# Expert tiles: second weights in two transfers, input pairs from ScalarE's queue, zero fill from the sync engine

## What was changed

The zero fills of `xs` (four transfers of 3036 KB) are issued by the sync engine behind its first loads, and no longer by ScalarE. The second weights of a tile are loaded as a transfer of 80 rows and one of 8, so that a tile's weight semaphore counts 48. Input pairs are issued by ScalarE: four pairs before its first tile, then pair j + 8 in step j, for even j.

```diff
+EVEN = 80
+AHEAD = 8
...
+            sp.wait_ge(zrow_ready, 2)
+            group = XTILES // 4
+            for n in range(4):
+                sp.dma_start(xs[n * group * P:(n + 1) * group * P, :].rearrange("(j p) c -> p j c", p=P),
+                             zrow[:, :].unsqueeze(1).broadcast_to([P, group, XW])).then_inc(xs_zero, 16)
...
-                sp.dma_start(w2[r], t["w2"][bass.ds(e * IH, IH), :]).then_inc(w_tile[r], 16)
-
-            def load_x(j):
-
-                r = j % XRING
-                for n in (j - XRING, j + 1 - XRING):
-                    if n >= 0:
-                        sp.wait_ge(o_sent[n % ORING], 16 * (n // ORING) + 16)
-                sp.dma_start(xg[:, r:r + 2, :], xs[j * P:(j + 2) * P, :].rearrange("(r p) c -> p r c", p=P)
-                             ).then_inc(x_pair[r // 2], 16)
+                sp.dma_start(w2[r][0:EVEN], t["w2"][bass.ds(e * IH, EVEN), :]).then_inc(w_tile[r], 16)
+                sp.dma_start(w2[r][EVEN:IH], t["w2"][bass.ds(e * IH + EVEN, IH - EVEN), :]).then_inc(w_tile[r], 16)
 
             for j in range(RING):
                 load_weights(j)
-            for b in range(2):
-                sp.wait_ge(xs_sent[b], 16 * TT * K3 // 2)
-            for j in range(0, RING - 2, 2):
-                load_x(j)
-            for j in range(RING, MAXTILES + 2):
-                if j < MAXTILES:
-                    load_weights(j)
-                if j % 2 == 0:
-                    load_x(j - 2)
+            for j in range(RING, MAXTILES):
+                load_weights(j)
...
             def down3(j, r, lap):
-                pe.wait_ge(w_tile[r], 32 * lap + 32)
+                pe.wait_ge(w_tile[r], 48 * lap + 48)
...
             exp_euk(0)
-            act.wait_ge(zrow_ready, 2)
-            group = XTILES // 4
-            for n in range(4):
-                act.dma_start(xs[n * group * P:(n + 1) * group * P, :].rearrange("(j p) c -> p j c", p=P),
-                              zrow[:, :].unsqueeze(1).broadcast_to([P, group, XW])).then_inc(xs_zero, 16)
-
...
             def split_tile(j, r, lap):
 
-                act.wait_ge(w_tile[r], 32 * lap + 32)
+                act.wait_ge(w_tile[r], 48 * lap + 48)
...
+            def load_x(j):
+
+                r = j % XRING
+                for n in (j - XRING, j + 1 - XRING):
+                    if n >= 0:
+                        act.wait_ge(o_sent[n % ORING], 16 * (n // ORING) + 16)
+                act.dma_start(xg[:, r:r + 2, :], xs[j * P:(j + 2) * P, :].rearrange("(r p) c -> p r c", p=P)
+                              ).then_inc(x_pair[r // 2], 16)
+
             def tile_step(j, r, lap):
 
                 static = isinstance(j, int)
                 if not static or j + 1 < MAXTILES:
                     split_tile(j + 1, (r + 1) % RING, lap + (r + 1) // RING)
+                if j % 2 == 0 and j + AHEAD < MAXTILES:
+                    load_x(j + AHEAD)
...
+            for b in range(2):
+                act.wait_ge(xs_sent[b], 16 * TT * K3 // 2)
+            for j in range(0, AHEAD, 2):
+                load_x(j)
             split_tile(0, 0, 0)
```

## The program it belongs to

```python
gu = x @ se_gate_up_w.T                       # shared expert, computed for all tokens
shared = jax.nn.silu(gu[:, :I_sh]) * gu[:, I_sh:] @ se_down_w.T
shared = shared * jax.nn.sigmoid(x @ shared_gate_w.T)
probs = jax.nn.softmax((x @ gate_w.T).astype(jnp.float32), axis=-1)
weights, sel = jax.lax.top_k(probs, 4)
cw = jnp.zeros((M, E)).at[jnp.arange(M)[:, None], sel].add(weights)
def step(acc, ews):                           # for each of the 60 experts
    w13_e, w2_e, cw_e = ews
    gu_e = x @ w13_e.T
    h = jax.nn.silu(gu_e[:, :176]) * gu_e[:, 176:]
    return (acc + cw_e[:, None] * (h @ w2_e.T), None)
```

## Baseline

| what | value |
|---|---|
| time, median of 3 runs (range) | 718.1 us (712.44 to 721.27) |
| profiled execution | 718.51 us |
| its span | 716.7 us |
| PE busy | 583.7 us (81%) |
| VectorE (DVE) busy | 540.6 us (75%) |
| GpSimd (POOL) busy | 362.5 us (51%) |
| ScalarE (ACT) busy | 267.0 us (37%) |
| first scatter to `xs` of the chain starts | about 408 us |
| first input pair issued | 435.82 us |
| share of "DMA arena<-xs" in the chain that ended last | 13% of the span |
| sync engine's queue, packet time | 37.4% of 16 engines |

### One profiled run, no edit

How to read it: one execution, slowest core, us unless ns; L and a number is a source line. 1 busy time by engine, 2 the same in 40 slices (tenths; PEclk the granted TensorE clock), 3 DMA queues, 4 the chain that set the end, 5 groups by cost and what they waited for, 6 DMA issues and landing times. The chain is left out here.

```text
span 716.7 us, 9813 instructions
## 1 busy us (share of the span) xinstructions
PE 583.7 (81%) x2549; PEld 423.5 (59%) x2564; DVE 540.6 (75%) x984; ACT 267.0 (37%) x558; POOL 362.5 (51%) x339
## 2 busy tenths in 40 slices
PE   0675689959988997899989997988889889889980
PEld 0455233437766665455564466877778778777770
DVE  5999899987999986499968214767666777676738
ACT  5020400053322325222233124656555656666620
POOL 3530375442766633298801771656555566565530
PEclk9996699989999997799979998999999999999995
DMA  8990011111101110001030852998888889998625
GB/s 289 342 313 1 0 30 29 30 51 38 45 27 39 44 44 1 15 30 44 16 132 8 266 179 77 288 273 262 269 258 250 265 274 280 273 279 250 187 99 196
DMA packets 62313, 103.78 MB, mean 145 GB/s; under 512 B 9126, under 2 KB 34539, under 8 KB 62137
## 3 DMA queue, kind: packets, MB, share of 16 engines
q1 hardware_dynamic: 44521, 82.24, 37.4%
q10 hardware_dynamic: 11840, 12.44, 5.5%
q0 software_dynamic: 5904, 8.56, 3.6%
HBM read 81.18 MB, written 29.74 MB: 155 GB/s over the span
## 5 line engine op out<-in xcount | busy, mean ns | idle before, releaser
L986 POOL DMA_INDIRECT y_out<-scanbuf,arena x91 | 145.8, 1602 | 111.2 <-ACT scanbuf L848 79.0
L1347 DVE TENSOR_TENSOR w_lo<-arena,w_hi 128x704 fp32r<-128x704 f32 x91 | 81.2, 893 | 39.1 <-ACT w_hi L830 39.0
L1061 DVE TENSOR_TENSOR_SCAN scanbuf<-decay,arena 128x256 f32<-128x256 f32 (+1 forms) x128 | 109.1, 907 | 0.0
L830 ACT CAST w_hi<-arena 128x704 fp32r<-128x704 f32 x91 | 71.2, 782 | 0.0
L632 PE MATMUL ps_acc<-w_hi,xg_hi 128*128 128x352 f32 x182 | 67.7, 372 | 0.6 <-DVE xg_lo L1350 0.6
L619 PE MATMUL ps_acc<-ident,arena 128*128 128x128 f32 x182 | 37.8, 291 | 32.3 <-DMA arena<-xs 31.7
L632 PE MATMUL ps_acc<-w_lo,xg_hi 128*128 128x352 f32 x182 | 59.7, 328 | 0.0
L632 PE MATMUL ps_acc<-w_hi,xg_lo 128*128 128x352 f32 x182 | 59.6, 327 | 0.0
L464 PE MATMUL ps_acc<-work,wring 128*128 128x512 f32 x128 | 57.6, 594 | 0.5 <-issue 0.5
L1076 DVE RECIPROCAL scanbuf<-scanbuf 128x256 f32<-128x256 f32 x32 | 55.8, 1745 | 0.6
L650 PE MATMUL ps_w<-arena,hT 88*128 88x256 f32 x184 | 47.3, 379 | 0.6 <-issue 0.6
(11 more groups left out here) (208 smaller groups left out, 1367.4 us busy)
## 6 DMA issues: line engine op xcount, KB each, us to landing
arena<-in_w SPq DMA_DIRECT2D x91, 352.0 KB
arena<-in_w SPq DMA_DIRECT2D x91, 176.0 KB
xs<-zrow ACTq DMA_DIRECT2D x4, 3036.0 KB, 21.9
arena<-xs SPq DMA_DIRECT2D x46, 264.0 KB, 4.9
wring<-in_w_l SPq DMA_DIRECT2D x11, 384.0 KB, 3.1
arena<-y_out SPq DMA_DIRECT2D x8, 512.0 KB, 6.9
wring<-in_w_l SPq DMA_DIRECT2D x10, 256.0 KB, 2.7
arena<-in_w_sh SPq DMA_DIRECT2D x1, 2304.0 KB, 9.2
```

The costliest lines, as they stand in the source:

```text
L830: nc.scalar.copy(w13_hi[:, r % 2, :], w13[r]).then_inc(wt_hi, 1)
L986: nc.gpsimd.indirect_dma_start(y_out, bass.IndirectOffsetOnAxis(ap=xg[:, j % XRING, C:C + 1].bitcast(I32), axis=0), o3[:, j % ORING, :], N ...
L1061: v.tensor_tensor_scan(out, dec, seg(src, s), 0.0, ALU.mult, ALU.add).then_inc(scan_step, 1)
L1347: v.tensor_tensor(w13_lo[:, r % 2, :], w13[r], w13_hi[:, r % 2, :].bitcast(F32), ALU.subtract).then_inc(wt_lo, 1)
```

## Timing with the edit

Change in run time: -2.6%.

The kernel after takes 698.62 us (median of 4 runs, 695.58 to 700.07) against 719.29 us before (median of 4 runs, 712.44 to 721.27): a ratio of 0.9736, 95% interval 0.9684 to 0.9788, so 20.7 us less. The profiled execution has a span of 696.7 us against 716.7 us.

A forecast was written before the change was run, and what follows sets the result against it. The prediction took unevenly loaded DMA transfers to bound the expert tiles: some 0.3 us off each of 83 tiles, 25 us at most, counted as 20, so 718.1 - 20 = 698 us, range 685 to 714 us.

The forecast's parts named there:

- The failed step: Expert tiles: a transfer limit with uneven load, DMA engines busy 0.86 to 0.92 on average; even filling saves 20 us.
- the input loads remove the same waits: Expert tiles: input loads, no longer behind 528 KB of weights per tile in one queue, add no further gain.
- The uneven deal of 88 rows: Second weights: 88 rows don't divide by 16 engines, 80 do; some engines may be full while the mean is near 0.9.
- The wrong aside: Weight loads in the expert tiles: the extra issues cost only sync engine time that is spare; no size given.
- The floor of 2.40 to 2.45 us per tile: Expert tiles: time per tile with DMA engines filled evenly, share times time, about what the matmul engine needs.
- The rival: Expert tiles: ScalarE held half a microsecond at each of 46 issues, 741 us without the balance gain; slower, chance 0.07.
- Moving the zero fills off ScalarE brings nothing: Kernel start: sigmoids follow the fills, but ScalarE's next piece comes only at 73.98 us, after 30.41 us waiting for VectorE.

## Afterwards

### Why the prediction was right, and where its reasons were not

The forecast was 698 us, 20 us less, from one mechanism: rows of the second weights that fall unevenly on the DMA engines. The time came out at 698.6 us. The number held; its explanation holds for at most about half of it, and only once another limit was gone. That the number fitted so closely is in part luck.

**Main cause.** Two limits lay one behind the other, and the change moved both. The first was the lead of the input pairs, the time from their issue to their use: they were issued behind weights that waited for PE and landed 5.1 us later, and PE waited 20.3 us for the 29 pairs of 160 us, 0.7 us each. By these numbers PE wanted a pair some 4.4 us after its issue, an estimate, or 1.6 tiles of 2.76 us. Issued four tiles earlier, from ScalarE's queue and with the second weights in one transfer, the kernel took 707.0 us against 718.1 us, a ratio of 0.9861 (that kernel has the fills on the sync engine too). With the same lead given in the kernel before from the sync engine's own queue, and nothing else changed, it took 713.5 us against 723.6 us on the same chip, a ratio of 0.9889. The second limit was how fast the weights come, seen only when the first was gone: ScalarE then waited 35.0 of 160 us for weights, and going on to 80 and 8 rows brought the ratio from 0.9861 to 0.9736, 1.3% (the two intervals leave about 0.5 to 2.0%).

**The failed step: which limit came first.** The prediction read the mean DMA share near 0.9 as full engines, gave the whole gain to the even split, and said that the input loads remove the same waits. The split alone, in the kernel before, made it slower: 726.0 us against 718.1 us, with the wait for input pairs unchanged (19.9 us against 20.3 us in 160 us). A share of 0.9 with a late issue is no proof that transfers are the limit. A hint was in sight: PE's idle time ended with input pairs, not with weights, and the sync engine waited 36.6 of 160 us for PE before it issued weights.

**The uneven deal of 88 rows, a supposition of the prediction, holds as a mechanism.** With the cut moved from row 80 to row 86, same bytes and same number of transfers, the kernel took 934 us (one run) instead of 698.6 us. The Trainium skill says how rows are dealt, in "DMA: Bandwidth & Descriptors", section "Why a DMA increments its semaphore by 16 and not by 1": the transfer goes over the largest number of engines, at most 16, that divides the slowest dimension of both its sides, the lowest-numbered ones first. By that, 88 rows use 11 engines, 80 use 16, 8 use 8, 86 use 2 and 2 use 2. The traces agree as to how many: against 88 rows in one transfer, the kernel with 80 and 8 has 1183 more packets under 512 B (10309 against 9126), 13 for each of 91 tiles, and 24 - 11 is 13; with 86 and 2 it has 7 fewer per tile, and 4 - 11 is -7. Which of the 16 engines are used, no row here shows.

How much of the second half belongs to the deal stays open. Two transfers of 44 rows use 11 engines each (11 small packets per tile more than one transfer of 88, and 22 - 11 is 11), and by that rule the same ones, so the fullest engine gets the same rows as with one transfer. They took 703.5 us, between the 707.0 us of one transfer and the 698.6 us of 80 and 8, and their interval (0.9731 to 0.9828) overlaps both. If the 3.5 us are real, then by that rule they come from the number of transfers and not from the deal.

**The wrong aside: the extra weight issues cost sync time that it has spare.** Before, the sync engine waited for PE 36.6 of 160 us, so it had some. The third issue used all of it: after, it waits for nothing, sends a tile's loads every 2.37 us where nothing holds it and 2.50 us on average, and is itself on the chain of waits. One more issue per tile, with the same bytes, took the ratio to the kernel before from 0.9736 to 1.0498, 0.0762 of 718 us or about 55 us. The same cost is the likely reason why the split alone was slower: its wait for PE fell from 36.6 to 2.1 us, and the input pairs, issued behind one more issue per tile, left PE waiting as before. The profiled execution shows only 2.0 of the 8 us, so this is not shown in full.

**The floor of 2.40 to 2.45 us per tile,** which the prediction took from DMA share times time, was near: 2.50 us was reached, 0.26 us less than before. Here lies the luck. With the waits for input pairs gone, what PE works per tile (2.35 us) and what the sync engine needs to issue a tile's loads (2.37 us) lie at nearly the same figure, so any reasoning that puts the floor of a tile near PE's own work comes out near 20 us, whichever limit it takes to be the first.

**The rival, ScalarE held at each of its new issues for half a microsecond (741 us),** didn't come. An issue takes 0.37 to 0.38 us between its casts in the stage, and none of PE's waits is put down to it; the fills' 24 us were the hold of four transfers of 3036 KB.

**Moving the zero fills off ScalarE brings nothing,** as forecast: its sigmoids ran 22.5 us sooner, what follows them 0.3 us. No run moved the fills alone; this is read from the profiles.

### What to carry to other kernels

When a load ends an engine's wait, look at when it was issued before asking how fast it moves: a short lead behind a gated queue looks like a full memory system. Deal rows in multiples of the number of DMA engines, but count the issuing engine's time for each transfer that this adds; here one issue more per tile (64, 16 and 8 rows) cost some 8% of the program's time against 80 and 8 rows (ratios to the kernel before of 1.0498 and 0.9736). When a change joins two remedies, each may be worth nothing, or less, without the other: here the split was 1.1% slower alone and 1.2 to 1.3% faster behind the longer lead.

### What the runs showed of the hardware that was not expected

- Cutting 88 rows at 86 instead of 80 made the program 34% longer (934.06 us against 698.62 us), at a mean DMA share of 0.42 to 0.49, and held the issuing engine up to 4.5 us at an issue.
- The count of packets under 512 B follows the number of engines that a transfer is dealt over. Against 88 rows in one transfer it moved by 29 per tile for 64, 16 and 8 rows, 13 for 80 and 8, 11 for 44 and 44, and -7 for 86 and 2, just as the engines by the deal above, 40, 24, 22 and 4 against 11.
- An issue's time on the sync engine differed from transfer to transfer: by median 0.32 us for the 80 rows and for the 8 rows, 0.48 us for 64 rows (never less) and 0.43 us for 16 rows (0.32 us at the least). Whether the shape or the place in the sequence does this was not tried.
- Issued four tiles earlier from the sync engine's queue, an input pair took 11.4 us to land, and nobody waited for it; from ScalarE's queue, with the second weights in one transfer too, it took 8.3 us, and 7.7 us in the kernel after. The Trainium skill says in "DMA: Bandwidth & Descriptors", section "Issuing engines are not separate DMA queues", that transfers of all issuing engines run on the same 16 DMA engines. The runs agree in this: with the longer lead, the ratios with the one queue and with the other lie within each other's interval (0.9889 and 0.9861).
- In the cut at row 86, where PE waited 48.0 of 160 us for split weights, its granted clock was 0.71 to 0.81 by stretch from 436 to 686 us; in the kernel after, where it waited 8.2 us for them, 0.91 to 1.00. These are means over stretches, between the two levels.
